# Token-shift rows copied by VectorE, layer 1's projections in float32, eps inside the statistics, and a new order

## The diff under test

The projections of layer 1 are one float32 product, as in layer 0; the rounded copies, their splits and their semaphores go. The identity product of the token shift in the feed-forward part is replaced by a VectorE copy of the first 64 columns from x_att into the PSUM bank, ahead of the shift product. The statistics buffer gets six more columns, set once, with which the aggregation yields the variance plus eps, and GpSimd's addition goes. Two steps on ScalarE run a Gelu on one element (gelu_table). ORDER is new for all steps.

```diff
-                pool.tensor_scalar(var_eps[:, i:i + 1], mean_var[:, i, 1:2], EPS, None, ALU.add).then_inc(var_made, 1)
-                pool.wait_ge(var_made, i + 1)
-                pool.tensor_tensor(rstd[:, i:i + 1], var_eps[:, i:i + 1], minus_half[:, 0:1],
+                pool.tensor_tensor(rstd[:, i:i + 1], mean_var[:, i, 1:2], minus_half[:, 0:1],
                                    ALU.pow).then_inc(rstd_made, 1)
-
-            def split_weights(k):
-
-                i = WEIGHT_ORDER[k]
-                pool.wait_ge(w_rounded, k + 1)
-                pool.tensor_tensor(wqkv_lo[:, i], wqkv_sb[:, 1, i], wqkv_hi[:, i],
-                                   ALU.subtract).then_inc(w_split, 1)
...
-            def round_weights(k):
-
-                i = WEIGHT_ORDER[k]
-                act.wait_ge(wqkv_loaded[3 + k], 16)
-                act.activation(wqkv_hi[:, i], wqkv_sb[:, 1, i], ACT.Copy).then_inc(w_rounded, 1)
...
+            def gelu_table(i):
+
+                act.wait_ge(filled, 1)
+                act.activation(act_set[:, 2 + i:3 + i], act_set[:, 0:1], ACT.Gelu)
...
+            extra = stats[:, :, 6:12].rearrange("p i (g k) -> p i g k", k=3)
+            dve.memset(extra[:, :, :, 0:2], 0.0)
+            dve.memset(extra[:, :, :, 2:3], D * EPS / 2)
...
-                dve.bn_stats(stats[:, u, :], x_in[:, u, :]).then_inc(in_measured, 1)
+                dve.bn_stats(stats[:, u, 0:6], x_in[:, u, :]).then_inc(in_measured, 1)
...
-            def hT_rest(n):
-
-                l, s, t, _ = place(n)
-                dve.wait_ge(hT_hi_ready, n + 1)
-                if l == 0:
-                    dve.wait_ge(xnT_copied, n + 1)
-                for rows, first in ((slice(0, HALF), t * P), (slice(HALF, P), t * P + 1)):
-                    ins = dve.tensor_tensor(hT_lo[rows, s, first:first + P], xT_bank(n)[rows],
-                                            hT_hi[rows, s, first:first + P], ALU.subtract)
-
-                ins.then_inc(hT_lo_ready, 1)
...
+            def first_half(n):
+
+                if n == TILES - 2:
+                    dve.wait_ge(qab_ready, TILES)
+                elif n == TILES - 1:
+                    dve.wait_ge(hid_ready, NHC * (n - 1))
+                elif n:
+                    dve.wait_ge(hid_ready, NHC * n)
+                else:
+                    dve.wait_ge(dec_added, SEQS)
+                dve.wait_ge(x_done, n + 1)
+                dve.tensor_copy(ffn_banks(n)[0][:, 0:HALF], x_att[:, n % NT, 0:HALF]).then_inc(half_copied, 1)
...
-                hi, lo = [h[:, s, t * P:(t + 1) * P] for h in (hT_hi, hT_lo)]
-                pe.wait_ge(w_rounded, WEIGHT_ORDER.index(i) + 1)
-                pe.matmul(bank, hi, wqkv_hi[:, i], start=True, stop=False)
-                pe.wait_ge(w_split, WEIGHT_ORDER.index(i) + 1)
-                pe.matmul(bank, hi, wqkv_lo[:, i], start=False, stop=False)
-                pe.wait_ge(hT_lo_ready, n - WHOLE + 1)
-                pe.matmul(bank, lo, wqkv_hi[:, i], start=False, stop=True).then_inc(done, 1)
+                pe.wait_ge(hT_ready, n + 1)
+                pe.wait_ge(wqkv_loaded[3 * l + WEIGHT_ORDER.index(i)], 16)
+                pe.matmul(bank, hT[:, s, t * P:(t + 1) * P], wqkv_sb[:, l, i], start=True, stop=True).then_inc(done, 1)
...
-                pe.matmul(bank[:, 0:HALF], ident[:], x_att[:, u, 0:HALF], start=True, stop=True,
-                          skip_group_check=True)
+                pe.wait_ge(half_copied, n + 1)
                 ins = pe.matmul(bank[:, HALF:D], shift_sb[:, 0:P], x_att[:, u, HALF:D], start=True, stop=t == 0,
                                 skip_group_check=True)
```

More of the change, by code:

```diff
@@ L37 @@
 EARLY_VALUES = 2
-WHOLE = 4
 WEIGHT_ORDER = [1, 0, 2]
@@ L50 @@
 ORDER = {
[L51 to L134, removed]
@@ L135 @@
-        "in_aggregate": [13, 18, 75, 81],
-        "ffn_aggregate": [206, 261, 312, 373, 443, 516, 530, 564],
+        "keep_busy": [1, 2, 3, 4, 5, 6, 7, 8, 9, 10, 12, 13, 16, 18, 20, 22, 24, 25, 27, 29, 31, 32, 33, 34, 37, 38,
+        40, 42, 43, 44, 46, 47, 50, 51, 53, 55, 57, 58, 59, 61, 63, 64, 65, 66, 67, 68, 74, 121, 124, 126],
+        "x_transpose": [28, 41, 100, 116, 251, 307, 372, 429],
+        "k_project": [35, 83, 110, 169, 260, 323, 383, 450],
+        "q_project": [49, 95, 128, 154, 264, 318, 389, 437],
@@ new lines @@
+        "dec_tokens": [75, 141],
+        "dec_query": [78, 139],
+        "v_project": [69, 101, 146, 214, 309, 367, 430, 468],
+        "dec_scores": [88, 163],
+        "dec_transpose": [107, 179],
+        "q_transpose": [104, 153, 197, 254, 304, 357, 436, 477],
+        "dec_context": [117, 189],
+        "k_transpose": [123, 168, 210, 269, 330, 380, 444, 487],
+        "scores": [133, 183, 226, 280, 343, 402, 457, 494],
+        "p_transpose_even": [150, 200, 257, 316, 376, 440, 474, 509],
@@ new lines @@
+        "p_transpose_odd": [161, 205, 267, 327, 386, 448, 476, 518],
+        "apply_values": [176, 220, 276, 339, 400, 463, 500, 529],
+        "output": [194, 239, 297, 360, 417, 489, 520, 548],
+        "shift": [203, 247, 306, 374, 425, 505, 530, 557],
+        "norm_transpose": [218, 263, 325, 388, 446, 523, 552, 574],
+        "up": [223, 233, 237, 271, 274, 292, 332, 337, 353, 393, 397, 413, 461, 480, 485, 532, 535, 546, 565, 569,
+        575, 580, 581, 584],
+        "down": [243, 300, 361, 421, 515, 553, 587, 590],
@@ new lines @@
+        "keep_busy_late": [524, 567, 571, 578],
+        "exp_table": [502],
+        "token_shift": [30, 45, 103, 120, 256, 315, 377, 432],
+        "k_square": [39, 91, 118, 177, 275, 338, 387, 456],
+        "dxw_copy": [81, 148],
+        "q_square": [52, 109, 137, 162, 268, 324, 399, 442],
+        "dq_copy": [86, 142],
+        "dec_masks": [60],
+        "v_copy": [76, 130, 164, 219, 317, 375, 445, 491],
+        "win_masks": [93],
+        "dec_exps": [99, 174],
+        "dpT_copy": [111, 184],
@@ new lines @@
+        "q_copy": [115, 159, 204, 262, 311, 371, 439, 481],
+        "k_copy": [127, 172, 215, 273, 336, 385, 449, 490],
+        "exps_even": [144, 193, 249, 303, 365, 423, 466, 504],
+        "exps_odd": [151, 196, 259, 320, 381, 435, 470, 508],
+        "p_copy_even": [156, 208, 265, 326, 392, 451, 484, 514],
+        "p_copy_odd": [167, 212, 270, 331, 394, 455, 488, 522],
+        "tanh": [136, 340],
+        "o_copy": [191, 235, 293, 354, 415, 486, 516, 544],
+        "norm_copy": [221, 266, 329, 390, 458, 526, 561, 576],
@@ new lines @@
+        "gelu": [229, 238, 240, 283, 286, 296, 346, 347, 359, 407, 408, 416, 479, 493, 495, 536, 539, 550, 568, 573,
+        579, 583, 585, 588],
+        "silu_tanh": [521, 559, 593, 597],
+        "in_stats": [11, 15, 77, 82],
+        "in_norm": [23, 26, 94, 105],
+        "tables": [36, 71, 89, 158],
+        "k_rope": [48, 98, 135, 185, 294, 358, 396, 459],
+        "k_sums": [54, 108, 125, 202, 279, 341, 391, 467],
+        "k_clip": [80, 112, 134, 211, 289, 351, 395, 472],
+        "q_sums": [62, 122, 152, 166, 277, 328, 401, 447],
@@ new lines @@
+        "dec_bias": [85, 155],
+        "q_clip": [70, 131, 157, 170, 282, 333, 405, 452],
+        "q_rope": [73, 113, 147, 173, 272, 334, 414, 453],
+        "dec_max": [96, 171],
+        "dec_inverse": [106, 178],
+        "dec_add": [132, 195],
+        "max_even": [140, 188, 232, 291, 352, 412, 462, 501],
+        "max_odd": [143, 192, 236, 314, 368, 427, 465, 503],
+        "x_add": [199, 245, 301, 364, 422, 492, 525, 554],
+        "ffn_stats": [207, 253, 310, 378, 431, 510, 537, 562],
@@ new lines @@
+        "ffn_norm": [217, 261, 322, 384, 443, 517, 547, 570],
+        "hidden": [230, 241, 242, 287, 290, 299, 350, 356, 362, 409, 418, 420, 483, 497, 498, 543, 549, 551, 572,
+        577, 582, 586, 589, 591],
+        "ffn_add": [248, 305, 369, 426, 519, 558, 592, 595],
+        "half_answer": [541, 560, 594, 598],
+        "gated_sum": [545, 564, 596, 599],
+        "inverse_std": [17, 21, 90, 92, 213, 258, 319, 382, 438, 513, 542, 566],
+        "k_sum": [56, 119, 181, 227, 312, 363, 403, 469],
@@ new lines @@
+        "k_inverse": [102, 149, 190, 216, 298, 355, 398, 475],
+        "q_inverse": [72, 138, 165, 234, 285, 335, 411, 454],
+        "q_sum": [79, 129, 175, 222, 278, 342, 419, 460],
+        "q_norm": [97, 145, 186, 244, 295, 348, 428, 464],
+        "k_norm": [114, 160, 198, 252, 321, 373, 434, 482],
+        "add_b2": [206, 250, 308, 370, 441, 496, 528, 556],
+        "inverse_sums": [180, 224, 281, 344, 404, 471, 506, 531],
+        "norm_values": [182, 225, 284, 345, 406, 473, 507, 534],
@@ L137 @@
+        "o_transpose": [187, 231, 288, 349, 410, 478, 511, 538],
+        "in_aggregate": [14, 19, 84, 87],
+        "ffn_aggregate": [209, 255, 313, 379, 433, 512, 540, 563],
+        "first_half": [201, 246, 302, 366, 424, 499, 527, 555],
+        "gelu_table": [228, 533],
 }
@@ L190, in program @@
         wqkv_sb = sb("wqkv_sb", [P, LAYERS, 3, INNER])
-        wqkv_hi = sb("wqkv_hi", [P, 3, INNER], F32R)
```

(63 more changed lines are left out.)

6 lines of the change are left out of this document (removed).

## The program it belongs to

```python
def _layer(x, wqkv, qs, ksc, wo, lg, lb, w1, b1, w2, b2):
    h = shift_token(x)            # second half of the features from the token before
    q, k, v = jnp.split(h @ wqkv, 3, axis=-1)
    q, k = rotary_xpos(l2norm(to_heads(q)) * qs, l2norm(to_heads(k)) * ksc)
    x = x + local_attention(q, k, to_heads(v)) @ wo      # 8 heads of 64, windows of 64
    h = shift_token(x)
    mu = h.mean(-1, keepdims=True)
    var = h.var(-1, keepdims=True)
    h = (h - mu) / jnp.sqrt(var + 1e-05) * lg + lb
    a, g = jnp.split(h @ w1 + b1, 2, axis=-1)
    return x + (a * jax.nn.gelu(g, approximate=False)) @ w2 + b2

xn = _layernorm(x)
s = _L0_attn_ref(xn, w_dec_attn, w_out, b_out)           # decay attention, tanh
y = xn
for l in range(2):
    y = _layer(y, ...)
out = x + s * silu(y)
```

## Where the time went without the edit

| what | value |
|---|---|
| time, median of 3 runs | 119.55 us (119.52 to 119.69) |
| profiled execution, span of the slowest core | 117.0 us (all cores 116.6 to 117.0) |
| TensorE busy | 107.7 us (92%) |
| ScalarE busy | 87.5 us (75%) |
| VectorE busy | 79.7 us (68%) |
| GpSimd busy | 78.5 us (67%) |
| chain that ended last, by engine | TensorE 42%, GpSimd 29%, ScalarE 10%, VectorE 9%, issue 7% |

### One profiled run, no edit

The page is one execution under the profiler, slowest core; times in us unless marked ns, Lnnn a source line. Parts: engine busy times, 40 slices in busy tenths (PEclk is TensorE's granted clock), DMA queues, the critical chain, the costliest instruction groups (busy, mean ns, idle before and its releaser), DMA issues.

```text
span 117.0 us, 3182 instructions; the slowest of 8 cores (116.6 to 117.0 us)
## 1 busy us (share of the span) xinstructions
PE 107.7 (92%) x1122; PEld 85.8 (73%) x1122; DVE 79.7 (68%) x221; ACT 87.5 (75%) x217; POOL 78.5 (67%) x87
## 2 busy tenths in 40 slices
PE   5999999999997999999899999989699999989780
PEld 4665756767896878789788888769488977878650
DVE  1439896992966855599739955895992184555762
ACT  4044699499796799929997999899849979982440
POOL 0507999999999998789848993995999102501200
PEclk9999999999999999999999999999999999999998
DMA  3799995310000001200000004000000021000010
GB/s 70 170 282 305 306 284 177 109 34 0 8 0 0 6 0 42 49 6 3 0 0 6 0 3 91 8 0 0 0 6 0 0 59 38 0 22 6 3 45 22
DMA packets 3887, 6.32 MB, mean 54 GB/s; under 512 B 558, under 2 KB 1966, under 8 KB 3872
## 3 DMA queue, kind: packets, MB, share of 16 engines
q1 hardware_dynamic: 3872, 6.12, 18.9%
HBM read 4.79 MB, written 0.26 MB: 43 GB/s over the span
## 4 chain that ended last, share of the span: by engine, by line
PE 42%; POOL 29%; ACT 10%; DVE 9%; issue 7%; DVEq 0%; ACTq 0%; POOLq 0%
PE psum L1136 6%; POOL k_rnorm L455 6%; POOL q_rnorm L461 6%; PE psum L915 4%; POOL qa L467 4%; POOL ka L486 4%; POOL ka L480 3%; PE psum L1067 3%; ACT prob L584 3%; PE psum L950 3%; POOL qa L473 3%; PE psum L1084 3%; PE psum L1046 2%; PE psum L1075 2%; POOL wqkv_lo L449 2%
## 5 line engine op out<-in xcount | busy, mean ns | idle before, releaser
L584 ACT ACTIVATE prob<-psum,nmax 128x128 f32<-128x128 f32 x64 | 17.5, 387 | 1.7 <-DVE nmax L787 1.5
L455 POOL TENSOR_TENSOR k_rnorm<-k_ssq_c,minus_half 128x8 f32<-128x8 f32 x8 | 13.1, 1643 | 6.7 <-DVE k_ssq_c L748 6.7
L1136 PE MATMUL psum<-hnT,w_sb 128*114 128x128 f32 (+1 forms) x96 | 13.8, 280 | 0.7 <-ACT hnT L608 0.7
L461 POOL TENSOR_TENSOR q_rnorm<-q_ssq_c,minus_half 128x8 f32<-128x8 f32 x8 | 13.2, 1645 | 0.1
L1136 PEld LDWEIGHTS psum<-hnT,w_sb 128*114 128x114 f32 (+1 forms) x96 | 11.5, 178 | 2.0 <-ACT hnT L608 1.2
L945 PE MATMUL psum<-wqkv_sb,hT 128*128 128x512 f32 x24 | 12.4, 609 | 0.0
L440 POOL TENSOR_SCALAR var_eps<-mean_var 128x1 f32<-128x1 f32 x12 | 2.7, 222 | 14.4 <-DVE mean_var L699 14.4
L620 ACT ACTIVATE gl<-psum,b_sb 114x128 f32<-114x128 f32 (+1 forms) x24 | 8.5, 367 | 4.5 <-PE psum L1136 4.2
L467 POOL TENSOR_TENSOR qa<-qa,qb 128x512 f32<-128x512 f32 x8 | 10.2, 1270 | 1.9 <-DVE qb L771 1.9
L787 DVE TENSOR_REDUCE nmax<-psum 128x4 f32<-128x512 f32 x16 | 10.4, 681 | 1.0 <-PE psum L1037 1.0
L836 DVE SCALAR_TENSOR_TENSOR hidT<-psum,b_sb,gl 114x128 f32<-114x128 f32 (+1 forms) x24 | 7.9, 345 | 3.8 <-ACT gl L620 3.5
(11 more groups left out here) (130 smaller groups left out, 303.2 us busy)
## 6 DMA issues: line engine op xcount, KB each, us to landing
wqkv_sb<-in_wqkv SPq DMA_DIRECT2D x6, 256.0 KB, 9.5
v_mid<-v_sb SPq DMA_DIRECT2D x8, 130.0 KB, 2.3
w_sb<-in_w SPq DMA_DIRECT2D x1, 682.0 KB
wo_sb<-in_wo SPq DMA_DIRECT2D x1, 512.0 KB, 10.2
late_sb<-in_late SPq DMA_DIRECT2D x1, 450.5 KB, 9.1
decode_sb<-in_decode SPq DMA_DIRECT2D x1, 448.0 KB, 7.2
rotate_sb<-in_rotate SPq DMA_DIRECT2D x2, 192.0 KB, 5.2
w_sb<-in_w SPq DMA_DIRECT2D x1, 342.0 KB
```

What stands on the lines that cost most here:

```text
L455: pool.tensor_tensor(k_rnorm[:, n % NT, :], k_ssq_c[:, n % 2], minus_half[:], ALU.pow).then_inc(k_rnorm_ready, 1)
L461: pool.tensor_tensor(q_rnorm[:, n % NT, :], q_ssq_c[:, n % 2], minus_half[:], ALU.pow).then_inc(q_rnorm_ready, 1)
L584: ins = act.activation(prob[:, n % 2, e, j * P:(j + 1) * P], S[e][:, j * P:(j + 1) * P], ACT.Exp, bias=nmax[:, n % 2, e, j:j + 1])
L1136: ins = pe.matmul(bank[0:H, cols], w1_sb[:, l, f], hnT[:, n % 2], start=True, stop=True)
```

## Timing with the edit

New time over old: 0.9899, so faster.

The changed kernel takes 118.98 us (median of 14 runs, 117.74 to 119.27) against 119.73 us of the kernel before in the same session. The ratio is 0.9899 with a 95% interval of 0.9869 to 0.9929. The quotient of the two medians alone is 0.994; four runs of the kernel before took 120.6 to 121.7 us, which the median leaves aside and the ratio in part does not. So the kernel is faster, by 0.6% (medians) to 1.0% (ratio). The predicted 117.7 us is just under the fastest run. Some runs of some kernels are slower because the cores of one die show a lower granted clock; the ratios leave them out.

The account below looks back on a forecast made before the run. GpSimd was taken to set the pace from 9.4 to about 47 us, mostly TensorE from 57 to 96, then a one-tile tail; 119.55 - 2.3 + 0.9 - 0.3 - 0.2 gave about 117.7 us, range 116.2 to 119.8.

Parts of the forecast that it names:

- The GpSimd stage: GpSimd's chain, 9.4 to about 47 us: weight-split subtractions and eps additions go, 3 us shorter work, 2.3 us coming through.
- The price of float32 on TensorE: TensorE's stage, 57 to 96 us: twelve float32 projections add 1.9 us, dropped identity product returns 1.0; net loss 0.9 us.
- The copy in place of the identity product: Half row's copy on VectorE ahead of the shift: about the same latency, VectorE's load about even.
- The tail: Last tile, passing through every engine: its eps addition between aggregation and power goes, saving 0.3 us.
- The table loads and the shorter way into a projection: Gelu table loads placed ahead, and no wait for the activations' rest before each projection: may give 0.2 us more.
- The order: New order of all steps: nothing certain counted for it.
- The strongest counter-case: TensorE, busy 92% of the span, absorbs the front's gain; dearer projections and extra hop add: near 120.3 us; slower 0.18.

## Looking back

### Why the prediction was right, and where its sum was wrong

**The main cause.** The new operations, the new order and, in it, the two one-element Gelu steps gain only together. With the new operations in the old order the kernel took 122.27 us (ratio 1.0186), with the old operations in the new order 121.27 us (1.0117), and with both new 118.98 us (0.9899). The typical core (the median of the eight spans, then over the runs) shows the same: 117.2 us before, 119.6, 118.8, and 115.7 after. With operations and order new but without the two Gelu steps it took 117.0 us, as good as no gain. The forecast counted operations, nothing for the order and at most 0.2 us for the Gelu steps together with a second item; that its direction and roughly its size came out is luck. The table gives the start of VectorE's last feed-forward sum, which closes the last tile.

| last feed-forward sum starts (core 4, us) | old order | new order |
|---|---|---|
| old operations | 113.2 | 114.7 |
| new operations | 116.2 | 111.6 |

(The new operations stood in the old order without the two Gelu steps; the new order's entries have them. Without them the new operations in the new order give 113.3 us, so 1.7 of the 4.6 us between the two lower entries are theirs. Whether they would gain in the old order too was not tried.)

**The GpSimd stage, forecast at -2.3 us: wrong, and the step that failed.** (Its parts, 1.23 + 1.28 + 0.9 us, add up to 3.4 us and not to the 3 us it counted.) The forecast read the chain from 9 to 47 us, which ran almost only over GpSimd, as time that a lighter GpSimd gives back. Float32 projections alone, in the old order, took 3.5 us of work from GpSimd and all of its share from the chain, and the time rose from 119.65 to 120.40 us, with TensorE, 91% busy, in 72% of the chain. In the changed kernel VectorE's feed-forward statistics of tile 2, which lie behind that stage, start at 55.5 us, in the one before at 55.6: nothing came through there. A chain names one of the limits; what a second one leaves over isn't in it.

In the new order GpSimd's work does count, but little of it. Three added subtractions, 3.1 us, lengthened the trace by about 0.5 us. The eps addition put back, 12 times 0.22 us and a hop, cost a typical core 0.7 us; it stands between an aggregation and a VectorE step that waits for the power. The time itself doesn't show that cost: 118.65 us against 119.37 of the kernel before on that chip, 0.6% under it, as the changed kernel is by its medians.

**The price of float32 on TensorE, forecast at +0.9 us with the identity product's 1.0 us already taken off: the unit was right, its balance depended on the order.** A float32 projection took 0.86 us in a full queue, as estimated, against 0.70. But of the 1.9 us that the forecast had for twelve of them, float32 alone in the old order showed 0.8 us, 58.4 against 57.6 us from the statistics of tile 2 to the last sum. In the new order the split projections put back made it about 1.1 us slower, so there float32 is a gain. The Trainium skill, page "FP8 and Floating Point Precision", section "TensorE Precision Notes", says that a true float32 product takes four passes through the array. The traces agree: 0.86 us against 0.23 us for one rounded product is a factor of 3.7, and three rounded products cost nearly as much as float32 does.

**The copy in place of the identity product, forecast as about the same latency: right in the new order only.** With the identity product back the typical core took 0.2 us more. In the old order TensorE sat idle 2.0 us, in four waits, in front of the shift product until the copy was there (its weight load 3.6 us, in largely the same waits); in the new order the two together 0.2 us. The new operations together made a typical core of the old order 1.3 us slower than float32 alone (119.6 against 118.3); there the copy and the eps columns weren't separated.

**The tail, forecast at -0.3 us for eps: its unit was right, the sum wasn't.** From the last x_add to the last sum the changed kernel takes 7.2 us (104.4 to 111.6), the one before 7.2 (106.0 to 113.2), and with the eps addition put back it is 7.5 (105.2 to 112.7). So the 0.3 us was there, and something else in the tail took it back; what, isn't settled.

**The table loads and the shorter way into a projection, forecast at -0.2 us: mis-sized.** Without the two Gelu steps the time was 120.57 us and the typical core 1.3 us slower. That isn't a gain that the kernel before had left open: its last Gelu load lay at 101.8 us right behind other work, and the Gelu followed at 103.1, neither with a wait. The new order moved the work so that the load would follow a wait of 2.06 us for the product, and the step fills that wait. The shorter way into a projection wasn't measured by itself.

**The order, counted as nothing: it decides the sign.** With all new operations, the new order is worth 3.9 us on a typical core (119.6 to 115.7), of which the Gelu steps, absent in the old order, are 1.3 us in the new one. On core 4 it gains 1.9 us by the statistics of tile 2 (57.4 to 55.5) and 2.7 us more after it. The end of the waits for the copy explains a part; the rest is spread over many small gaps and wasn't taken apart.

**Why the gain of 1.5 us on a typical core shows as 0.6 to 1.0% of time.** In 10 of 14 runs one to three cores took 116.7 to 117.5 us, and the slowest of eight is the time. The new order puts VectorE's first table product of layer 1 at about 14 us, where it waits, on some cores, for a load of constants (late_sb). The wait alone does no harm: one core waited 0.80 us and took 115.4 us. But it can move VectorE's next steps, which go from SBUF to SBUF, into a product of 1.04 us on GpSimd, and there a step that otherwise takes 0.34 us took 1.12 to 1.15. In the traces of the experiments the four cores with such a stretched step, and only they, ended a microsecond or more above their kernel's typical core. The changed kernel's late runs weren't traced, so for them this is inferred. With that one step moved back the time was 118.21 us (ratio 0.9827), and in three of four runs no core was over 116.1 us. The forecast of 117.7 us is near the runs without a late core, 117.7 to 118.4; it had no term for this.

**The strongest counter-case** said that TensorE absorbs the front's gain and the dearer projections and the extra hop come on top, near 120.3 us. As a mechanism it was right for the old order: float32 alone 120.40 us, all operations 122.27 us. The new order, with the Gelu steps in it, is what kept it from happening.

### What to carry to other kernels

When two engines are both near full, the chain of waits names only one: before counting the removal of work as time, ask how far the other engine's queue would let the step move. In a kernel with one fixed order of steps per engine, a cheaper operation that adds a hop needs other work put between its two ends, so price the operation and the order together, and test them crosswise. A wait for a load that only some of eight cores meet can cost the time more than its own length, as it shifts an engine's next steps against those of its neighbour: 0.38 us of wait, over a microsecond at the end. So place steps that wait for a load well behind its usual landing, and look for steps that grow longer, not only for waits.

### What the runs showed of the hardware that was not expected

- A VectorE step between two SBUF buffers (128x128, float32) takes 0.33 to 0.35 us, but 1.12 to 1.15 us where it starts with a GpSimd product of 128x512 (1.04 us), and ends with it: seen on two cores, with 0.86 us in two more cases of partial overlap.
- The landing of one and the same load differs between cores of one execution: VectorE's step after late_sb started at 14.26 us without a wait on one core and at 15.24 us on another, after 0.92 us of waiting.
- An activation follows a table load at once: 1.29 us from the load's start to the next instruction's.
- One chip ran this program below full clock: mean granted 0.97 to 0.99 on most cores. On core 2 of the kernel with the added subtractions the granted clock, full in the first 10 us, was 0.93 of 2.4 GHz on the mean from 10 to 20 us and 0.94 from 20 to 30 us, where TensorE was busy throughout, and full again from 30 us on; on core 4 it was 0.93, then 0.81, then 0.98 from 30 to 44 us, and full after. The kernel before took 121.4 us there instead of 119.7.
